# Token routing of a transformer layer: from a block of its own to turns inside the rounds around it

## The edit

The routing is cut into 125 turns (`ALL_TURNS`), numbered j: 0 to 53 are the iterations, 54 the keys, 55 to 118 the MAX8 and MATCH_REPLACE8 one at a time, 119 to 124 what follows them. The iterations are kept in another form: a block of ten works on exponentials that ACT made once; each iteration is one VectorE instruction (smaller of value and threshold, scaled, summed), and one logarithm ends the block.

The first 30 batches (`EARLY`) are routed in phases 30 (`route`: one turn in each odd step from 27), 31 (`top`: one in each step) and 32 (`slots`: one in each of steps 0 to 41). The route rows are read in phase 30. All turns work on 64 rows, whatever the number of batches. The heavy weights are loaded and split in phase 32; in phase 33 the slots are transposed and written out, and the rows of the first batch are loaded and split. The seam block is gone (its VectorE code is that of the turns), and buffers of the first stage are used again in the last.

The last two batches are routed (g = 1) inside phases 1 to 25 of the last stage, a turn ahead of each of the five `LATE_TILES`; phase 26 transposes their slots (`sl`) and writes them.

```diff
-ROUTE_FROM = 24
-def turns(step):
-    first, last = (max(0, (at_ - ROUTE_FROM) * ITERS // (64 - ROUTE_FROM)) for at_ in (step, step + 1))
-    return range(first, last)
+EARLY = NB - 2
+SPAN = 10
+BLOCKS = 5
+TURNS = ITERS - 1 + BLOCKS
+HALVES = 2 * (NKV // 8)
+ALL_TURNS = TURNS + 1 + HALVES + 6
+LATE_TILES = (("ga", 1), ("oT", 0), ("q", 0), ("k", 0), ("k", 1))
+def turns(has, step):
+    if "route" in has:
+        return range((step - 27) // 2, (step - 27) // 2 + 1) if step >= 27 and step % 2 else range(0)
+    if "top" in has:
+        return range(19 + step, 20 + step)
+    if "slots" in has:
+        return range(83 + step, min(84 + step, ALL_TURNS))
+    return range(0)
+def late_turns(p, has, tile):
+    if "turn" not in has or tile not in LATE_TILES:
+        return range(0)
+    first = len(LATE_TILES) * (p - 1) + LATE_TILES.index(tile)
+    return range(first, min(first + 1, ALL_TURNS))
...
-    ("T 7 heads", "O 6 heads", "v 1 gather", "O 7 heads"),
+    ("T 7 heads", "O 6 heads", "v 1 gather", "O 7 heads", "sl 0 late", "sl 1 late"),
...
+        def route_turn(dve, link, g, j):
+            b, t = divmod(j, SPAN + 1)
+            if j < TURNS and t == 0:
+                if b == 0:
+                    dve.wait_ge(r_in, 32 * (g + 1))
+                    if g:
+                        dve.wait_ge(r_score, g)
+                    link(nc.vector.reduce_max(smax[:, :], s_r, AX.X))
+                    from_ = na1
+                else:
+                    dve.wait_ge(r_l, BLOCKS * g + b)
+                    link(nc.vector.tensor_tensor(na[:, :], ref[:, :], ln[:, :], ALU.add))
+                    from_ = na
+                link(nc.vector.tensor_tensor(ref[:, :], from_[:, :], smax[:, :], ALU.min))
+                nc.vector.tensor_scalar(over[:, :], from_[:, :], ref[:, 0:1], 20.0, ALU.subtract, ALU.min).then_inc(r_low, 1)
+                nc.vector.tensor_scalar(low, s_r, ref[:, 0:1], 20.0, ALU.subtract, ALU.min).then_inc(r_low, 1)
+            elif j < TURNS:
+                i = SPAN * b + t - 1
+                if t == 1:
+                    dve.wait_ge(r_e, 2 * (BLOCKS * g + b + 1))
+                else:
+                    dve.wait_ge(r_c, (ITERS - 1) * g + i)
+                nc.vector.scalar_tensor_tensor(out=junk_r, in0=low, scalar=cc[:, (t - 1) % 2:(t - 1) % 2 + 1],
+                                               in1=invk[:, 0:1].broadcast_to([R, S]), op0=ALU.min, op1=ALU.mult,
+                                               accum_out=cc[:, t % 2:t % 2 + 1]).then_inc(r_c, 1)
+            elif j == TURNS:
+                dve.wait_ge(r_l, BLOCKS * (g + 1))
+                link(nc.vector.tensor_tensor(na[:, :], ref[:, :], ln[:, :], ALU.add))
+                link(nc.vector.tensor_scalar(low, s_r, na[:, 0:1], 0.0, ALU.subtract, ALU.min))
+                dve.sem_inc(r_key, 1)
+                link(nc.vector.scalar_tensor_tensor(out=key, in0=low, scalar=-2.98e-8, in1=low, op0=ALU.is_lt, op1=ALU.mult))
+                link(nc.vector.tensor_scalar(work[0], key, LOWEST, None, ALU.max))
+                link(nc.vector.tensor_copy(key, work[0]))
+            elif j <= TURNS + HALVES:
+                h = j - TURNS - 1
+                n = h // 2 % 2
+                if h:
+                    dve.wait_ge(r_top, HALVES * g + h)
+                if h == 2 * (NQ // 8):
+                    link(nc.vector.tensor_copy(thr[0:NB, :], top[0:NB, 1, 7:8]))
+                if h % 2 == 0:
+                    nc.vector.max(top[:, n, :], work[n]).then_inc(r_top, 1)
+                else:
+                    nc.vector.match_replace(work[1 - n], top[:, n, :], work[n], NEG).then_inc(r_top, 1)
+            else:
+                part = j - TURNS - 1 - HALVES
+                if part == 0:
+                    dve.wait_ge(r_top, HALVES * (g + 1))
+                    link(nc.vector.tensor_copy(thr[NB:R, :], top[NB:R, 1, 7:8]))
+                    link(nc.vector.memset(one, 1.0))
+                    link(nc.vector.tensor_scalar(gt, key, thr[:, 0:1], None, ALU.is_gt))
...
+                else:
+                    if g:
+                        dve.wait_ge(r_end, 16)
+                    nc.vector.tensor_scalar(slot, gt, -1.0, None, ALU.add).then_inc(r_slot, 1)
+                    dve.wait_ge(r_score, g + 1)
+                    link(nc.vector.tensor_scalar(inv, score, -1.0, 1.0, ALU.mult, ALU.add))
+                    nc.vector.tensor_tensor(chosen, inv, score, ALU.add).then_inc(r_slot, 1)
+        def route_turn_act(act, g, j):
+            b, t = divmod(j, SPAN + 1)
+            if j < TURNS and t == 0:
+                act.wait_ge(r_low, 2 * (BLOCKS * g + b + 1))
+                nc.scalar.activation(low, low, ACT.Exp).then_inc(r_e, 1)
+                nc.scalar.activation(cc[:, 0:1], over[:, :], ACT.Exp).then_inc(r_e, 1)
+            elif j < TURNS and (t == SPAN or j == TURNS - 1):
+                act.wait_ge(r_c, (ITERS - 1) * g + min(SPAN * (b + 1), ITERS - 1))
+                nc.scalar.activation(ln[:, :], cc[:, t % 2:t % 2 + 1], ACT.Ln).then_inc(r_l, 1)
+            elif j == TURNS:
+                act.wait_ge(r_key, g + 1)
+                nc.scalar.activation(score, low, ACT.Exp).then_inc(r_score, 1)
...
+                            if "slots" in has:
+                                sp.wait_ge(s_s2, 32 * curs)
+                                sp.wait_ge(s_pv, 16 * curs)
+                                for to, from_ in zip([whq] + w_in, (h_q, h_k, h_v, h_out_w)):
+                                    sp.dma_start(to, from_.rearrange("(c p) e -> p c e", p=P)).then_inc(h_w, 16)
...
+                            if "tail" in has and "prev" not in has:
+                                sp.wait_ge(r_slot, 1)
+                                sp.dma_start(slot_d, slot).then_inc(r_end, 16)
+                                sp.wait_ge(h_wlo, 3)
+                                for n in range(2):
+                                    sp.dma_start(norm[:, n, :, :].rearrange("p t e -> p (t e)"),
+                                                 seq(norm_d, n).rearrange("a p e -> (a p) e")).then_inc(h_norm[n], 16)
...
+                                sp.wait_ge(r_zero, 1)
                                 for r in range(2):
-                                    sp.dma_start(s_r[r * NB:(r + 1) * NB, :],
-                                                 route_d[:, r * T:(r + 1) * T, :].rearrange("b t s -> b (t s)")).then_inc(r_in, 16)
...
+                            if "slots" in has:
+                                for n, (from_, to) in enumerate(zip(w_in, (whk, whv, who))):
+                                    pool.wait_ge(h_whi, n + 1)
+                                    nc.gpsimd.tensor_tensor(to[:, LO, :, :], from_, to[:, HI, :, :], ALU.subtract).then_inc(h_wlo, 1)
+                            if "tail" in has and "prev" not in has:
...
+                                pool.wait_ge(h_norm[0], 16)
+                                nc.gpsimd.tensor_copy(nsplit[:, HI, :, :], norm[:, 0, :, :]).then_inc(h_nhi, 1)
+                                pool.wait_ge(h_nhi, 1)
+                                nc.gpsimd.tensor_tensor(nsplit[:, LO, :, :], norm[:, 0, :, :], nsplit[:, HI, :, :],
+                                                        ALU.subtract).then_inc(h_split, 1)
...
-                            def balance(i):
-                                act.wait_ge(r_t, 2 * i + 2)
-                                nc.scalar.activation(e_r, low, ACT.Exp, bias=nm[:, 0:1], accum_out=se[:, 0:1]).then_inc(r_e, 1)
-                                act.wait_ge(r_e, i + 1)
-                                nc.scalar.activation(ln[:, :], se[:, :], ACT.Ln).then_inc(r_l, 1)
...
-                                    if "route" in has:
-                                        for i in turns(4 * m + k):
-                                            balance(i)
+                                    if "slots" in has and (m, k) in ((2, 2), (3, 2), (4, 0)):
+                                        n = ((2, 2), (3, 2), (4, 0)).index((m, k))
+                                        act.wait_ge(h_w, 16 * 7)
+                                        nc.scalar.activation((whk, whv, who)[n][:, HI, :, :], w_in[n], ACT.Copy).then_inc(h_whi, 1)
+                                    for j in turns(has, 4 * m + k):
+                                        route_turn_act(act, 0, j)
...
-                            def balance(i):
-                                if i == 0:
-                                    dve.wait_ge(r_init, 6)
-                                    dve.wait_ge(r_in, 32)
-                                    link(nc.vector.reduce_max(smax[:, :], s_r, AX.X))
-                                else:
-                                    dve.wait_ge(r_l, i)
-                                    nc.vector.tensor_scalar(na[:, :], ln[:, :], nm[:, 0:1], logk[:, 0:1], ALU.subtract,
```

(43 more changed lines are left out.)

249 lines of the change are left out of this document (102 added, 147 removed).

## What the kernel has to compute

```python
x = layernorm(x + attention_16_heads_with_LoRA(x))
light = local_attn(ln(x), Wqkv, Wout_l)                # 8 heads, windows of 64 tokens and their neighbours
sq, iq = route(x, rt_q, 128); skv, ikv = route(x, rt_kv, 256)
heavy = heavy_attn(x[br, iq], x[br, ikv], skv, ...) * sq[..., None]
out = null_q everywhere, heavy at iq; x = layernorm(x + out + light)

def route(x, token, k):                                # one row of 512 scores for each batch
    s = x @ token; logk = log(min(k * 9 / 8, 512)); b = -s
    for _ in range(50):
        a = logk - logsumexp(s + b); b = -relu(s + a)
    return top_k(exp(s + a + b), k)
```

## Baseline

| | |
|---|---|
| Runs | 4730.23 us median (4729.91 to 4734.87) |
| Profiled execution | 4737.43 us, span 4735.7 us |
| PE, DVE, ACT, POOL busy | 4325.6 (91%), 3183.9 (67%), 2465.2 (52%), 1299.3 (27%) us |
| Mean granted TensorE clock | 0.965 |

### Its profile

How to read it: one execution, slowest core, us unless ns; L and a number is a source line. 1 busy time by engine, 2 the same in 40 slices (tenths; PEclk the granted TensorE clock), 3 DMA queues, 4 the chain that set the end, 5 groups by cost and what they waited for, 6 DMA issues and landing times. The chain is left out here.

```text
span 4735.7 us, 76919 instructions
## 1 busy us (share of the span) xinstructions
PE 4325.6 (91%) x27192; PEld 2661.0 (56%) x27192; DVE 3183.9 (67%) x6303; ACT 2465.2 (52%) x5279; POOL 1299.3 (27%) x1367
## 2 busy tenths in 40 slices
PE   5899999999999999999999999999998439999998
PEld 2355555555555555555555555555554338888887
DVE  5666777766666667676666676776663566666665
ACT  1555555555555555555555555555555514444443
POOL 1122222222222222222222222222212114343443
PEclk7899999999999999999999999999999669999998
DMA  4211122211122212222111222211100011121221
GB/s 133 83 64 64 64 70 71 70 64 64 64 67 71 68 64 66 68 72 75 64 64 64 65 71 69 69 64 64 59 31 14 6 58 63 63 79 63 79 66 60
DMA packets 192662, 307.38 MB, mean 65 GB/s; under 512 B 40416, under 2 KB 80288, under 8 KB 192288
## 3 DMA queue, kind: packets, MB, share of 16 engines
q1 hardware_dynamic: 190352, 301.95, 19.5%
...
...
## 5 line engine op out<-in xcount | busy, mean ns | idle before, releaser
L678 DVE TENSOR_REDUCE nmax<-PS 128x2 f32<-128x1024 f32 x1024 | 1250.0, 1223 | 527.2 <-PE PS L939 526.0
L562 ACT ACTIVATE probs<-PS 128x1024 f32<-128x1024 f32 x1024 | 1048.1, 1024 | 656.5 <-PE PS L924 655.9
L509 POOL TENSOR_TENSOR pl_own<-pl_own,recl 128x768 f32<-128x768 f32 x192 | 281.6, 1466 | 1105.7 <-DVE recl L742 1105.7
L789 PE MATMUL PS<-probs,vx 128*17 128x512 f32 x4096 | 544.8, 604 | 0.0
L924 PE MATMUL PS<-qs,ks 50*128 50x512 f32 x2048 | 516.7, 500 | 15.3 <-ACT probs L562 12.4
L939 PE MATMUL PS<-ks,qs 48*128 48x512 f32 x2048 | 442.9, 428 | 53.0 <-DVE nmax L678 33.9
L541 ACT ACTIVATE pl_own<-PS,nml 128x256 f32<-128x256 f32 (+1 forms) x768 | 336.7, 449 | 116.8 <-DVE nml L687 59.8
L924 PEld LDWEIGHTS PS<-qs,ks 50*128 50x128 f32 x2048 | 193.8, 184 | 324.5 <-issue 237.4
L1238 ACT ACTIVATE ph<-PS,nmh 128x257 f32<-128x257 f32 x256 | 118.3, 475 | 313.8 <-DVE nmh L1269 313.8
L886 PEld LDWEIGHTS PS<-ident,pl_own 128*128 128x128 f32 x1344 | 142.7, 142 | 234.4 <-ACT xn L541 94.8
L939 PEld LDWEIGHTS PS<-ks,qs 48*128 48x128 f32 x2048 | 198.2, 189 | 126.0 <-DVE nmax L678 85.3
...
## 6 DMA issues: line engine op xcount, KB each, us to landing
parts_d<-parts SPq DMA_DIRECT2D x256, 256.0 KB, 2.0
qs<-parts_d SPq DMA_DIRECT2D x768, 64.0 KB, 2.2
ks<-parts_d SPq DMA_DIRECT2D x768, 64.0 KB, 2.2
...
```

The lines of the kernel that those rows point to most:

```text
L509: nc.gpsimd.tensor_tensor(wide, wide, recl[:, h, 0:3].rearrange("p (j a) -> p j a", a=1) .broadcast_to([P, 3, 2 * P]), ALU.mult).then_inc( ...
L562: nc.scalar.activation(probs[:, 2 * (n % 3):2 * (n % 3) + 2, :], PS[:, 2:4, :], ACT.Exp).then_inc(s_p, 1)
L678: nc.vector.reduce_max(top[:, u // 2 % 4, u % 2, :], PS[:, into:into + 2, :], AX.X, negate=True).then_inc(s_max, 1)
L789: ins = nc.tensor.matmul(PS[32 * r:32 * r + W1, PV_BANK, :], vx[par][:, t, 4 * hg + r, :], probs[:, 2 * ((32 * curs + 2 * m + r // 2) % 3) ...
```

## Forecast, written ahead of the run

TensorE was taken to bound the long regular stages, and routing the 195 us between them. Terms -66 + 1.5 - 40 + 3 + 9 + 8 + 5 = -79.5 gave 4651 us against 4730.2, range 4622 to 4690.

## Timing with the edit

Faster: a run takes 1.8% less time than it did.

The changed kernel takes 4643.3 us (median of 4 runs, 4642.2 to 4651.2) against 4730.1 us before: ratio 0.9818, 95% interval 0.9801 to 0.9835, that is 87 us faster. In a second set of runs it took 4645.5 us, ratio 0.9823 (0.9808 to 0.9838). The forecast was 4651 us with a range of 4622 to 4690. Of all executions in this document one was slow, of the kernel with the turns in the attention part alone (13111 us); it counts in that kernel's median and not in its ratio.

The account below looks back on a forecast made before the run.

Parts of the forecast that it names:

- The seam (-66): Between phase 33's light write and the last stage's first gather matmul: routing block goes, 69.0 us becomes 3; range 60 to 68.
- Rival 5: The seam stays: routing's last turn is late and phase 33 waits; 4690 us with 40 us late; chance 0.03.
- Phase 32 from its first pair maximum (-40): Phase 32 from step 26: without round trips over two engines, 81 of 122 us; bounds -25 and -57.
- Rival 4: Phase 32 shorter still, with phase 31's period of 10.7 us, and phases 30 and 31 hiding their turns: 4630 us; chance 0.14.
- Phase 32 up to there (+3): Phase 32 to step 25: 26 turns mostly in VectorE's waits, plus a weight cast on ScalarE; 0 to 8 us longer.
- Phase 31 (+9): 64 turns in VectorE's idle time: +6 over four periods, +3 for key turn and block starts; bounds 3 and 20.
- My sign for the phase: Phase 31 would show 100 to 107 us in the profile if the prediction was right.
- Phase 30 (+8): 19 turns in odd steps from 27: +1.3 us per period in 4.5 periods, plus two block starts; bounds 3 and 15.
- The last stage (+5): 125 turns ahead of five tiles in phases 1 to 25, mostly hidden in existing waits; low 0, high 15 us.
- Rival 2: A turn takes 1.3 us or contention with GpSimd holds: +10 to +25 us, about 4672; chance 0.15.
- Rival 1: Turns not hidden at the last stage's five tiles, each pushing its tile: +97, 4743 us, slower; chance 0.04.
- Rival 3: Phases 30 and 31 lose 20 us more as VectorE saturates and TensorE's clock falls; phase 32 saves 25: 4686; chance 0.14.

Follow-up runs that it names:

- attention part alone: Against the changed kernel, turns of phases 31 and 32 lie only in steps 26 to 63, three for every two steps; 4664.8 us, ratio 0.9845 to before.
- old-place kernel: Iterations in the new form, but all batches routed in phase 32 and the seam, as before the change; 4695.1 us, ratio 0.9927 to before.
- weights later: Against the changed kernel, GpSimd's three weight subtractions moved between the normalizations of phase 32's attention part; 4642.0 us, ratio 0.9815 to before.
- kernel without late turns: Against the changed kernel, the last two batches are not routed, so it is not a complete version; 4629.8 us, ratio 0.9769 to before.

## Looking back

### Why the prediction was nearly right, step by step

- **The seam (-66): right.** 72.8 became 6.4, -66.4, and the old-place kernel, which keeps it, has 64.9. Rival 5 fell: the last turn was in time.
- **Phase 32 from its first pair maximum (-40): mis-sized, -62.** The gain is outside my bounds of -25 and -57. The mechanism was right, the round trips over two engines were the bound; the step that failed is the one from "TensorE is mostly at half clock" and 12 us of its work in a period to 13 us for a period. The profile shows periods of 9.1 and 9.2 us, with 8.6 and 6.1 us of TensorE's work and clocks of 1.00 and 0.82. The clock of 0.62 before came with a TensorE that was busy 48% of the time; in the changed kernel it was busy 72% at 0.91, and I had carried the state of the old bound over into the new one. To the last reciprocal the sum had 56 us and the trace 41.6; for the rest 25 and 16.2. For the rest the clock is the likely reason: at 0.61 it took 25.4 us (attention part alone, though four long turns lie in it too), at 1.00 16.2. For a period it is a small part: at 0.61 one without turns took 10.3 us (weights later), not 13. The period with the six last turns was 16.4, forecast 17.5. Rival 4 described this stage (bound 10.7), but not the others.
- **Phase 32 up to there (+3): too low.** 50.6 us before, 59.2 and 56.7 after: +9 and +6, one just outside the bound of 8. I had counted ScalarE's cast and no contention; the three subtractions that the change puts on GpSimd cost 5 us of it, as the kernel with the weights later showed. The attention part of that kernel gave some of them back, so its total doesn't confirm them.
- **Phase 31 (+9): too low, +15 and +16,** inside the bounds of 3 and 20. I had followed one period and found it 1.5 us longer, four of them +6. The period with eight threshold turns is 0.1 longer; the two ahead of it, with the iteration turns and the key turn, are 3.7 and 3.2 (3.7 and 2.4 in the second profile). I had nothing for the chain ahead of the attention part, and it is 8 us longer (10 in the second profile). My sign for the phase, 100 to 107 us, was meant with the cut of the earlier trace rows, which lies some 5 us later in the work; by that cut the phase was 95.7 us and became some 111, so the sign failed. Moving the turns didn't remove the cost: 64 turns cost 15 us, 57 in the attention part alone 20, 38 there 12, on the average 0.23 to 0.35 us a turn. VectorE idles 30% of the phase, and that average says little about a single period.
- **Phase 30 (+8): +5.3 and +4.0**, inside the bounds of 3 and 15.
- **The last stage (+5): too low, +10.6 and +16.5** by the table, and 13 to 19 against the kernel without late turns; my bound was 15. "Turns of 0.75 to 0.8 fit in all five" held for the 64 threshold turns, whose batches are 25.9 us. It failed for the iterations in the two places beside GpSimd: batches of 27.3 to 28.2 us, and ten of them in a row some 268 us where I had 259 to 262. A batch above 27 us was my own sign of being wrong. The price of that was in the text, 9 us for ten turns at 1.7, named and left out of the sum; the trace bears it out with 2.5 us for one. Of the two row groups I weighed, the 32 MAX8 without an outlier spoke for an instruction of another kind; the tensor_scalar of 1.66 us in the earlier trace rows was the nearer sign. Rival 2, "or the contention holds", is what happened in this stage. Rival 1 did not: a turn that is not hidden anywhere would have shown in the 25.9 us of the threshold batches.
- **The sum:** the term that I had as -40 came out 22 better, the +3 3 to 6 worse, phase 31 6 to 7 and the last stage 6 to 12 worse, phase 30 3 to 4 better. The errors cancelled: that the total was within 8 us is luck, its parts were up to 22 us off. Rival 3 (the last rounds fill up and TensorE's clock falls) did not come in the changed kernel, where phases 30 and 31 have 0.97 and 0.90, but the kernel with the attention part alone has its picture: 0.78 and 0.73 in phase 31's last two periods.
